# More of an attention's row sums added up by GpSimd, and its powers moved in its order

## The edit

Chunks 3 and 8 join those that GpSimd adds up, so that an ordinary batch has eight additions and three chunks with sums' products of their own. The powers of a batch are made in that batch behind the first two additions, in place of at the end of the batch before it. TensorE's wait for the additions stands behind chunk 11's values, in place of ahead of them.

```diff
-POOLED = [0, 1, 2, 4, 6, 7, 9]
+POOLED = [0, 1, 2, 3, 4, 6, 7, 8, 9]
 POOLED_AT = 11
 
-POOL_ORDER = [1, 2, 4, "D0", "D1", 6, 7, "D2", 9, "D3", "W"]
+POOL_ORDER = [1, 2, "W", 3, 4, "D0", "D1", 6, 7, "D2", 8, 9, "D3"]
...
                     if what == "W":
-                        if left:
-                            power_c(b.next())
+                        if not b.first:
+                            power_c(b)
...
-                if c == POOLED_AT:
-                    pe.wait_ge(pooled, pooled_at(b, POOLED[-1]))
                 for w in [0] + [1] * (c not in POOLED) + [2] * (c == POOLED_AT):
+                    if w == 2:
+                        pe.wait_ge(pooled, pooled_at(b, POOLED[-1]))
                     for g in range(G0):
```

## What the kernel has to compute

```python
q = split_heads(layernorm(x) @ Wq + bq)        # 8 batches, 56 queries
k = split_heads(ctx @ Wk + bk)                 # 1500 keys per batch
v = split_heads(ctx @ Wv + bv)
scores = einsum('bhqd,bhkd->bhqk', q, k)
attn = softmax(scores)                         # exp(s - max) / sum over the keys
out = einsum('bhqk,bhkd->bhqd', attn, v) @ Wo + bo
```

## The kernel as it stood

| what | value |
|---|---|
| time, median of 3 runs | 636.99 us (635.81 to 637.71) |
| profiled execution, its own time | 633.11 us |
| its span | 631.3 us |
| TensorE matmul busy | 565.3 us, 90% of the span |
| VectorE busy | 471.6 us, 75% |
| GpSimd busy | 368.7 us, 58% |
| ScalarE busy | 335.6 us, 53% |
| GpSimd additions of exponentials (line 936) | 48, mean 2093 ns |
| mean granted TensorE clock | 0.968 |

### One profiled run, no edit

How to read it: one execution, slowest core, us unless ns; L and a number is a source line. 1 busy time by engine, 2 the same in 40 slices (tenths; PEclk the granted TensorE clock), 3 DMA queues, 4 the chain that set the end, 5 groups by cost and what they waited for, 6 DMA issues and landing times.

```text
span 631.3 us, 11446 instructions
## 1 busy us (share of the span) xinstructions
PE 565.3 (90%) x4361; PEld 365.7 (58%) x4361; DVE 471.6 (75%) x923; ACT 335.6 (53%) x655; POOL 368.7 (58%) x280
## 2 busy tenths in 40 slices
PE   8769999989999999797788989989899998989884
PEld 7435555555656554465445656667576665756563
DVE  4876889898988899986787868757676785865343
ACT  2516556556555554664157665665666465644420
POOL 5035575656666667733567768584775749575320
PEclk9969999999999999999999999989899898999997
DMA  3643404040403130122264544435354344234000
GB/s 116 137 122 102 130 28 110 15 123 4 121 17 108 31 93 2 50 69 80 49 162 97 149 98 102 113 80 135 76 133 98 77 120 97 62 86 99 1 0 16
DMA packets 20376, 52.19 MB, mean 83 GB/s; under 512 B 6167, under 2 KB 10072, under 8 KB 20258
## 3 DMA queue, kind: packets, MB, share of 16 engines
q1 hardware_dynamic: 19888, 51.33, 31.5%
q10 hardware_dynamic: 434, 0.13, 0.1%
HBM read 16.42 MB, written 0.23 MB: 26 GB/s over the span
## 4 chain that ended last, share of the span: by engine, by line
PE 64%; DVE 13%; issue 8%; POOL 7%; ACT 3%; DMA 2%; SPq 2%; POOLq 0%; DVEq 0%; ACTq 0%
PE banks L1418 10%; PE banks L1211 7%; PE banks L1171 7%; PE banks L1133 7%; PE banks L1404 6%; PE banks L1381 5%; POOL arena L982 4%; PE banks L1155 4%; PE banks L1114 4%; DVE arena L618 4%; PE banks L1117 3%; DVE arena L461 3%; PE banks L1428 2%; PE banks L1111 2%; PE banks L1202 2%
## 5 line engine op out<-in xcount | busy, mean ns | idle before, releaser
L618 DVE SCALAR_TENSOR_TENSOR arena<-banks,arena 128x500 f32<-128x500 f32 x192 | 129.9, 732 | 43.1 <-POOL arena L982 21.8
L461 DVE TENSOR_REDUCE arena<-banks 112x1 f32<-112x500 f32 x192 | 124.0, 674 | 30.2 <-PE banks L1133 29.4
L982 POOL TENSOR_TENSOR arena<-arena 128x1500 f32<-128x1500 f32 x32 | 99.3, 3104 | 43.4 <-DMA arena<-arena 42.0
L936 POOL TENSOR_TENSOR arena<-arena 125x896 f32<-125x896 f32 x48 | 100.5, 2093 | 33.5 <-ACT arena L1602 32.1
L1686 ACT ACTIVATE arena<-banks 125x448 f32<-125x448 f32 (+1 forms) x112 | 58.0, 518 | 104.1 <-PE banks L1404 102.3
L1602 ACT ACTIVATE arena<-banks 125x896 f32<-125x896 f32 x96 | 87.6, 914 | 13.2 <-PE banks L1155 12.3
L1418 PE MATMUL banks<-arena 125*128 125x224 f32 x360 | 91.4, 366 | 0.0
L627 DVE TENSOR_REDUCE arena<-banks 120x2 f32<-120x1500 f32 (+1 forms) x32 | 56.9, 1778 | 32.7 <-PE banks L1381 22.2
L1211 PE MATMUL banks<-arena,wk_hi 128*128 128x500 f16 x192 | 58.8, 389 | 16.3 <-DVE arena L618 15.6
L1133 PE MATMUL banks<-arena 96*112 96x500 f16 x192 | 71.3, 401 | 1.7 <-DVE arena L461 0.8
L1404 PEld LDWEIGHTS banks<-ident,arena 120*125 120x125 f32 (+1 forms) x416 | 59.4, 188 | 21.3 <-issue 10.4
(11 more groups left out here) (193 smaller groups left out, 843.2 us busy)
## 6 DMA issues: line engine op xcount, KB each, us to landing
arena<-arena SPq DMA_DIRECT2D x128, 187.5 KB, 3.4
arena<-arena SPq DMA_DIRECT2D x96, 93.8 KB, 2.2
ctx_nat<-in_ctx SPq DMA_DIRECT2D x8, 672.0 KB
ctx_nat<-in_ctx SPq DMA_DIRECT2D x5, 750.0 KB
arena<-in_ctx SPq DMA_DIRECT2D x2, 750.0 KB
ctx_nat<-in_ctx SPq DMA_DIRECT2D x3, 250.0 KB
arena<-arena SPq DMA_DIRECT2D x2, 375.0 KB, 9.5
arena<-in_cos SPq DMA_DIRECT2D x1, 750.0 KB, 4.2
```

The costliest lines, as they stand in the source:

```text
L461: dve.tensor_reduce(max3[0:112, k // 3, k % 3:k % 3 + 1], bank[0:112, 0:NB], AX.X, ALU.max)\
L618: ins = dve.scalar_tensor_tensor(out=to, in0=bank, scalar=kb[:, a:a + 1], in1=table_j[:, cols_j], op0=ALU.add, op1=ALU.mult)
L936: pool.tensor_tensor(psum[0:KP], pt[0][0:KP] if k == 1 else psum[0:KP], pt[c % RING_P][0:KP], ALU.add).then_inc(pooled, 1)
L982: pool.tensor_tensor(kr[b.s][:, a, 0:S], kr[b.s][:, a, 0:S], us[a % 2], ALU.add)\
```

## Measured

Change in run time: +2.9%.

The changed kernel took 653.78 us (median of 6 runs, 650.48 to 659.57) against 636.86 us before (635.81 to 637.71): 16.9 us longer, ratio 1.0287 with a 95% interval of 1.0254 to 1.0319. The profiled execution took 654.46 us (span 652.3), that of before 633.11 us (span 631.3), so the two traces lie 21 us apart, somewhat more than the medians; the profiled execution of before is shorter than any of the six timed ones.

A forecast was written before the change was run, and what follows sets the result against it. The first attention was taken as bound by TensorE, which waits for GpSimd's fourth diagonal. First and middle batches -0.9, seventh +3.1, last +1.5 and -0.4 sum to +3.3 us: 640.3 us, range 635.0 to 643.0.

The forecast's parts named there:

- a middle batch gains nothing, and loses nothing: Middle batches of the first attention: TensorE gains the sums' time but waits for the fourth diagonal; 0.1 us gained each.
- GpSimd work without a pause for 21.4 us: Middle batch, from the third exponential: seven additions, powers and four diagonals; fourth diagonal ends at 195.0, against 195.1 before.
- would be waited off again: First attention: TensorE loses its gain waiting for the fourth diagonal; 0.1 us left per middle batch, 0.35 in the first.
- the seventh batch is 3.1 us longer: Seventh batch: fourth diagonal ends at 255.4 instead of 252.3, and VectorE's chain behind the accumulator's copy moves with it.
- the powers' new place costs 1.5 us in the last batch, 1.1 us with the saved sum: Last batch: powers some 5 us later, ScalarE waits, 3 us hidden, about 1.5 us left; eighth chunk gives back 0.4.
- 3 us fall into a wait that TensorE has anyway: Last batch: 3 us of ScalarE's wait for the later powers hidden in an existing TensorE wait, leaving about 1.5 us.

## Afterwards

### Why the prediction was wrong

Forecast were 640.3 us (635.0 to 643.0), 0.5% slower; measured were 653.8 us. The direction was right, the loss was five times the forecast one, and its main cause was not in the forecast at all. In the profiled execution the first attention took 21.3 us more: 7.0 in the five middle batches, 6.8 in the seventh, 4.1 in the last and 3.45 in the first.

**The main cause.** VectorE's small instructions on the way to TensorE stand still while GpSimd adds exponentials, each until the end of the addition that is running. Under its diagonals they do the same. These held instructions are the cause of the middle batches' loss and part of the first and seventh batches'. The move of the powers and the two added additions each put an addition over such an instruction. The 56-column product that normalises a batch went from 0.22 to 1.41 us, and one of the two-column steps that split the maxima from 0.17 to 0.82 us; a middle batch grew from 30.18 to 31.57 us. The other two-column step of the split went from 0.16 to 0.84 us under a diagonal in the seventh batch. The number that shows the mechanism: with nine chunks and the powers back in their old place the kernel took 651.5 us, and with nothing else changed but these two-column steps rewritten as reductions it took 641.2 us, while the same rewriting made the kernel before 1.2 us slower. Moving the powers alone, with six additions as before, lengthened the product to 1.41 us and a middle batch by 1.18 us, as much as the product lost, although it adds no work. The kernel took 647.7 against 635.9 us, but not all of these 11.8 us are contention: its last batch was 4.8 us longer, with ScalarE waiting 6.38 us for the later powers. The Trainium skill says it in "SBUF — State Buffer", section "Who interferes with whom": VectorE and GpSimd share one pair of SBUF ports, locked for a whole instruction, for which a VectorE instruction competes when both its inputs lie in SBUF or when it is a tensor-scalar in a two-port mode, and a tensor-reduce never. The traces agree for the additions: held instructions of those two kinds end 0.02 to 0.07 us behind GpSimd's, while reductions, the 500-column ones at 0.67 us too, keep their time under it. Under GpSimd's powers the trace doesn't agree: there the same product took 0.22 us in the kernel before, as without them.

**That a middle batch gains nothing, and loses nothing (forecast -0.1 us, measured +1.39).** This is the step that failed first of all. It was worked out from GpSimd's queue alone, with VectorE's durations taken over from the kernel before. From the third exponential to the end of the fourth diagonal the forecast had GpSimd work without a pause for 21.4 us; it took 22.8 us, 1.86 of them idle. So its queue wasn't the only limit: the fourth diagonal had another 0.31 us to wait for VectorE, whose instructions had grown by 1.84 us in the batch. With the powers back and the two-column steps rewritten, eight additions gave a batch of 30.49 us, 0.1 us more than the 30.36 of six additions with the same rewriting. So the reading that the time of the two sums' products taken off TensorE (0.75 us) would be waited off again fits what was measured, and the contention came on top.

**That the seventh batch is 3.1 us longer.** It was 6.8 us longer in the profiled execution. With only the order of the last batch changed, so with the same instructions up to there, it was 3.6 us longer in another execution, at the full clock (30.54 against 26.98 us); the other 3.2 us came with a granted clock of 0.79 and 0.72, which fell after TensorE had stood still for 1.98 us behind the two-column steps that split the maxima (1.36 and 0.84 us). The size of the term was about right for the executions with the full clock, but that is partly luck, as the reason given was not the only one. With nine chunks, the powers back and the two-column steps as reductions this batch was still 1.8 us longer than before, so GpSimd's queue can be part of it; the held instructions are another.

**That the powers' new place costs 1.5 us in the last batch, 1.1 us with the saved sum.** The wait was seen, the term was mis-sized: the last batch was 4.1 us longer, and with the powers ahead of the additions in this batch alone 0.9 us, the kernel then taking 649.8 us. That puts 3.2 us on the powers, at most: TensorE's granted clock in this batch was 0.81 with the whole change, 0.86 with the powers first and 0.93 before, so part of the 3.2 and of the 0.9 us goes with the clock. ScalarE stood 6.60 us for the powers. The forecast took them to be 5 us late and 3 us of that to be hidden, which leaves 2 and not the 1.5 of its sum. The failed step was that 3 us fall into a wait that TensorE has anyway: VectorE's chain that made this wait (lines 588 to 592) was itself lengthened by GpSimd's additions in the kernel before, its steps at lines 589 and 592 to 2.46 and 1.72 us. With the powers later these took 0.69 and 0.16 us, the chain was over at 279.8, and TensorE waited 6.79 us for ScalarE instead, until 282.56.

**What else moved.** The later place of TensorE's wait for the additions was not tried alone; in a middle batch of the changed kernel they end at 171.33, and TensorE, held by the fourth diagonal to 172.6, finds them done either way. The first batch ends 3.45 us later in the trace. Of this 1.0 us was there ahead of the change, at a lower granted clock (0.50 in place of 0.67 from 34 to 44 us), and 2.0 us are a two-column step held twice by an addition (1.49 and 0.83 in place of 0.17 us).

Still open is why the clock fell in the seventh batch of one execution and not in the other. With nine chunks, the powers back and the reductions 4.9 us remain over the kernel before; what share of them is GpSimd's queue and what the clock of the last two batches is open too.

### What to carry to other kernels

Before work is moved to GpSimd, or moved within its queue, list VectorE's instructions that run beside it and have two inputs in SBUF or are tensor-scalars from SBUF to SBUF. In this kernel each of them lost the rest of the addition that it met, however short it was itself, so the two-column step at the end of a chain mattered more than a 500-column reduction. An instruction of GpSimd that seems badly placed can be what keeps the heavy ones away from such a step. Where the order can't be helped, try to write the small steps as reductions: here they passed under an addition untouched (0.15 to 0.16 us).

### What the runs showed of the hardware

- GpSimd's powers don't hold up VectorE as its additions do: in the kernel before the two-input product started 2.0 us into the 2.59 us of the powers and took 0.22 us. They read SBUF too, 12 columns in place of 2 x 896. The port rule of the Trainium skill ("SBUF — State Buffer", "Who interferes with whom") speaks of the whole instruction; here the measurement differs and decides. The powers themselves took 2.59 us where they started under VectorE's two-input product of line 534 (168.60 to 169.22 us), and 2.28 us in the changed kernel, where they did not.
- Between two additions in a row (2.23 us apart) the waiting VectorE instruction gets its turn: line 471 left at 153.46, behind the third of four additions, not behind the fourth.
- The same instructions in the seventh batch took 33.73 us in one execution and 30.54 us in another, the granted clock being 0.79 and 0.72 in the one and 1.00 in the other.
